# Moving a block of VectorE work one round earlier in each turn of a searched attention

### What is the reference?

```python
for s in range(2):
    logits = (Xa @ W1) @ W2 @ (Xa @ W3).T           # 4096 x 4096
    # keep the largest softmax weights of each row until their sum reaches 0.9
    A = softmax(where(keep, logits, -inf))
    Xf = Rf @ Xf
    Xb = Rb @ Xb
    Xa = A @ Xa
    Z = Z + (Xf @ U1[s] + Xb @ U2[s] + Xa @ U3[s])
```

### Which lines change?

In a step of more than one round the exchange now stands behind the first mass round and its advance. The first step has one round and keeps its order.

```diff
             for r in range(1, R + 1):
                 dve_mass(dve, p, 0, r)
                 if r == 1 and not first:
                     dve_settle(dve, k - 1, o)
                 dve.drain()
                 dve_mass(dve, p, 1, r)
                 dve.drain()
                 dve_advance(dve, p, r)
-                if r == 2:
+                if r == 1 and R > 1:
                     dve_exchange(dve, k, o, first, last)
             dve_candidates(dve, p, 0, main)
             if R == 1:
                 dve_exchange(dve, k, o, first, last)
```

### What did one profiled run look like?

The page is one execution under the profiler, slowest core; times in us unless marked ns, Lnnn a source line. Parts: engine busy times, 40 slices in busy tenths (PEclk is TensorE's granted clock), DMA queues, the critical chain, the costliest instruction groups (busy, mean ns, idle before and its releaser), DMA issues. The chain is left out here.

```text
span 4296.7 us, 59012 instructions
## 1 busy us (share of the span) xinstructions
PE 3123.0 (73%) x17028; PEld 2206.0 (51%) x17028; DVE 3096.5 (72%) x7586; ACT 1599.0 (37%) x1611; POOL 299.0 (7%) x167
## 2 busy tenths in 40 slices
PE   0999851767676676847389857838989888691888
PEld 0888730545464555613255534525555555581677
DVE  3444528888889889269889888988888984157533
ACT  2344414556465555333134422424433442212100
POOL 0777200000000000000000000000000000002000
PEclk9999986888888888979799988969999998896999
DMA  4999440000000000115244434414545444331476
GB/s 141 367 383 382 155 158 0 5 4 4 4 5 3 5 4 4 45 45 151 74 131 139 142 110 119 135 57 142 150 141 151 139 133 122 112 101 45 174 253 237
DMA packets 357044, 501.96 MB, mean 117 GB/s; under 512 B 28800, under 2 KB 229824, under 8 KB 356800
## 3 DMA queue, kind: packets, MB, share of 16 engines
q1 hardware_dynamic: 347584, 487.06, 34.3%
q10 hardware_dynamic: 9216, 12.59, 0.8%
HBM read 390.48 MB, written 109.05 MB: 116 GB/s over the span
## 5 line engine op out<-in xcount | busy, mean ns | idle before, releaser
L55 PE MATMUL a_ps_o<-VF,a_WT 128*128 128x256 f32 x4096 | 927.4, 381 | 0.0
L55 PEld LDWEIGHTS a_ps_o<-VF,a_WT 128*128 128x128 f32 x4096 | 779.0, 191 | 121.3
L503 ACT ACTIVATE a_WT<-a_ps_t 128x512 f32<-128x512 f32 x512 | 295.8, 596 | 1370.0 <-PE a_ps_t L405 1367.4
L55 PE MATMUL a_ps_s<-a_ring 128*128 128x512 f16 x3072 | 734.4, 380 | 42.8 <-DMA a_ring<-fbs_d 35.7
L55 PE MATMUL a_ps_l<-KH,QS 128*128 128x512 f16 x512 | 245.4, 479 | 675.1 <-DVE a_E L555 664.4
L603 DVE SCALAR_TENSOR_TENSOR a_work<-a_E,a_point 128x4096 f32<-128x4096 f32 x128 | 573.9, 4484 | 10.5 <-issue 1.0
L55 PEld LDWEIGHTS a_ps_s<-a_ring 128*128 128x128 f16 x3072 | 290.8, 98 | 368.2 <-DMA a_ring<-fbs_d 68.4
L55 PEld LDWEIGHTS a_ps_l<-KH,QS 128*128 (+1 forms) x512 | 57.8, 113 | 818.8 <-DVE a_E L555 739.6
L55 PE MATMUL sx_ps<-V,sx_hl 128*128 (+2 forms) x3072 | 353.0, 278 | 105.2 <-POOL sx_hl L1136 96.4
L55 PEld LDWEIGHTS sx_ps<-V,sx_hl 128*128 128x128 f16 x3072 | 301.5, 99 | 156.6 <-issue 98.0
L405 PE MATMUL a_ps_t<-ident,a_factor 128*128 128x128 f32 x2048 | 319.7, 294 | 84.0 <-ACT a_WT L503 57.5
(11 more groups left out here) (240 smaller groups left out, 3382.2 us busy)
## 6 DMA issues: line engine op xcount, KB each, us to landing
a_ring<-fbs_d SPq DMA_DIRECT2D x544, 256.0 KB, 3.2
sx_raw<-adj_t_in SPq DMA_DIRECT2D x128, 512.0 KB, 5.6
hl_d<-sx_hl SPq DMA_DIRECT2D x128, 512.0 KB, 5.0
a_ring<-hl_d SPq DMA_DIRECT2D x512, 128.0 KB, 2.9
sh_raw<-adj_t_in SPq DMA_DIRECT2D x128, 512.0 KB, 4.4
VF<-rows_d SPq DMA_DIRECT2D x16, 512.0 KB, 7.1
fb_d<-a_second ACTq DMA_DIRECT2D x32, 256.0 KB, 2.0
mfb_rows<-fb_d SPq DMA_DIRECT2D x32, 256.0 KB, 2.6
```

The lines of the kernel that those rows point to most:

```text
L55: return nc.tensor.matmul(out, lhsT, rhs, start=start, stop=stop, skip_group_check=True)
L503: act.activation(WT[:, m % HC], ps_t[:, m % TS], ACT.Copy).then_inc(wT_copied, 1)
```

### How fast was the old version?

| what | before |
|---|---|
| time, median of 3 (range) | 4294.97 us (4290.31 to 4297.6) |
| profiled execution, its time / span | 4298.51 us / 4296.7 us |
| PE busy | 3123.0 us (73%) |
| DVE busy | 3096.5 us (72%) |
| ACT busy | 1599.0 us (37%) |
| L603 (mass rounds), 128 of them | 573.9 us, 4484 ns each |
| L793 (weights), 64 of them | 283.0 us, 4423 ns each |
| L555 (logit copies), 256 of them | 306.7 us, 1223 ns each |
| granted TensorE clock, mean | 0.883 |

### Did it help?

New time over old: 0.9973, so close to no change.

| what | before | after |
|---|---|---|
| time, median of 7 each (range) | 4294.27 us (4290.31 to 4297.60) | 4281.19 us (4279.70 to 4287.23) |
| ratio, 95% interval | | 0.9973 (0.9961 to 0.9984) |
| profiled execution, its time / span | 4298.51 / 4296.7 us | 4287.23 / 4285.4 us |
| granted TensorE clock, mean | 0.883 | 0.883 |

A forecast was written before the change was run, and what follows sets the result against it. VectorE's work bounds the turns, the TensorE-ScalarE loop being almost as long; behind the last exchange TensorE sets the end. Moving the exchange shifts only the phase: 4295.0 - 11.9 = 4283.1 us, predicted 4283, range 4277 to 4293.

The forecast's parts named there:

- The first exchange comes 11.9 us earlier: Second step: the first exchange comes before the second mass round, 11.9 us earlier, and every later exchange follows, the last too.
- The move shortens no turn: Second step: VectorE's loop (about 99 us) and the TensorE-ScalarE loop both run exchange to exchange, so moving it shortens neither.
- No factor waits for its threshold: Thresholds come some 74 us after a middle exchange and 65 after the last, before ScalarE starts factors at 89 and 88.
- The gain isn't made in the last turn by itself: Second step: the shift starts at the first exchange and every later one follows; the step ends 11.9 us earlier.
- The stages behind are shifted whole: Stages behind the second step keep their length and are shifted whole, with the step ending 11.9 us earlier.
- The stall of VectorE that the forecast named as the way to slower: VectorE's other order stalls issue 2 us or more each turn: 30 us lost in 15 turns, 4313 us; slower: chance 0.08.

### Why was the prediction right?

In these paragraphs a turn works on one group of rows, and the exchange is the block in it in which VectorE forms the weights of the group before and copies the logits of the next group. The search is VectorE's work between the exchanges: mass rounds, each a sum over the group's two tiles and the step to a new trial value, then a last stage that ends in the threshold. ScalarE makes from the threshold the factors that the next weights need.

The forecast was 4283 us in a range of 4277 to 4293, 11.9 us faster; 4281.19 us was measured, 13.1 us between the medians (ratio 0.9973, 0.9961 to 0.9984, which is 7 to 17 us), and 11.6 us within the step of the two traces. The main cause is that one mass round of VectorE, 11.9 us, moved from ahead of the first exchange to behind the last one. Ahead of the first exchange ScalarE is idle for VectorE (33.67 us before the change, 21.57 after it), behind the last TensorE and ScalarE set the end and VectorE has idle time for the round. Each of the 15 exchanges that follow comes earlier by nearly the same phase, 10.8 to 12.3 us.

*The first exchange comes 11.9 us earlier.* Right: its first logit copy came 27.2 us after the start of the search before and 15.4 us after the change, and the first weights, one turn later, after 112.5 and 100.4 us. With the change in all turns but the last the first weights came after 100.8 us, with the change in the last turn alone after 112.5 us, and with the exchange moved another half round ahead after 92.7 us.

*The move shortens no turn.* Right, but for the reason only in part. From the first weights to the last exchange it took 1546.2 us before and 1547.5 us after. The prediction took both loops, VectorE's and the one through TensorE and ScalarE, as starting at the exchange. A kernel with the new order in all turns but the last, whose last exchange was 12.1 us later than the changed kernel's, lost only 5.6 us at the end of the step: ScalarE's first copy of transposed weights follows the exchange by 12.5 us when ScalarE is still busy with its factors and stores, and by 5.6 us when it is not. So the loop through TensorE and ScalarE starts partly at ScalarE's own work, not at the exchange. That didn't matter for the change, where the exchange stands in the same place to ScalarE's work in every turn (the first copy follows it by 12.1 to 13.0 us in all 15 turns of both traces), but it made the estimate for that kernel too low (3 us of the gain left, 6.0 measured). The forecast also gave VectorE's loop as about 99 us; in three turns it is 157 us, in both traces, as VectorE repeats a search there. The move leaves that as it was.

*No factor waits for its threshold.* Right but for the first group's. The forecast took the room from a middle turn and from the last: the threshold was to come 74 and 65 us after the exchange and came after 74.0 and 65.3, and ScalarE starts the factors at 88.8 and 87.4 us. In the first turn ScalarE has nothing else to do and does wait for the threshold, 31.22 us before and 43.01 us after the change, because that threshold comes no earlier. This costs nothing, as the factor was still ready 12.1 us before VectorE took it up. That VectorE's work is hidden behind the last exchange was shown by adding to it: with 18 us of VectorE passes more the ratio to the kernel before was 0.9972, and only VectorE's wait shrank, from 24.60 to 6.97 us.

*The gain isn't made in the last turn by itself*, which the forecast said by letting the shift start at the first exchange: with the new order in the last turn alone the kernel took 4298.2 us against 4297.7 (ratio 0.9998, 0.9989 to 1.0008), as VectorE then waits 13.76 us for ScalarE's factor where it waited 1.71.

*The stages behind are shifted whole.* Right: 667.1 and 667.8 us from the last weights to the end of the span.

*The stall of VectorE that the forecast named as the way to slower*, 2 us or more in each turn, didn't come: the mass rounds (L603) take 573.9 us in both pages of the profile, and the waits before them sum to 10.5 and 10.1 us.

The 1.2 us between the forecast gain and that of the medians are within what the runs spread (4279.70 to 4287.23 us), and nothing is claimed of them. The size rests on the traces.

The Trainium skill, in "Perfetto Trace Analysis", section "Optimization Strategy", says that where the most-contended engine changes over time, a kernel may gain by interleaving the regimes. The traces agree, with the 11.6 us of the step: the old order kept a round of VectorE in its own regime at the start, where from 1875 to 1903 us VectorE was busy for 24.9 us and TensorE for none, and the new one lays it beside the regime of TensorE and ScalarE at the end, where from 3534 to 3637 us of the old trace TensorE was busy for 81.7 us and VectorE for 56.3.

### What carries over to other kernels?

In a loop over software-pipelined turns, moving a block from ahead of the exchange to behind it changes no turn's length if the engine does the same work between two exchanges; it is won once, at the ends: ask whether the block was exposed ahead of the first exchange, and whether there is idle time for it behind the last. Then look at each turn for the consumer that the moved block may now delay, and subtract the two times. Here a middle turn had 89 - 74 = 15 us of room, of which moving the exchange another 8.0 us ahead used half; the first turn had least, 12.1 us, of which 4.2 were left. Doing the move only in the last turn, where the engine already waited for another, won nothing, and leaving it out of the last turn alone gave up about half of it (6.0 of 11.6 us kept).

### What had not been expected of the hardware

The same work from the first weights to the last exchange took 1546.2, 1547.5, 1546.5, 1545.8 and 1550.4 us in five traces (before, changed, new order in the last turn alone, exchange half a round further ahead, four passes more at the end), whose middle turns differ only in the place of the exchange or not at all. The changed kernel and the one with the passes have the very same turns there and lie 2.9 us apart. Effects of 3 us in such a step can't be read from single traces; the 8 to 12 us here can. What makes the difference stays open.
